# Reordering the first layer of a two-layer recurrent block: key factors in the value rows, fp32 score blocks, compressor columns in the signature product, scale and shift on VectorE

## Chip, core and metric

The kernel runs on one core of one Trainium2 chip. The metric is the device time of one execution in microseconds, given as the median of several runs. Profiled executions are told by their span, from the first to the last instruction of the core, and by their own device time, which is a little longer than the span.

## What is computed

The input is x, two sequences of 1024 tokens with 128 features. Two layers follow one another; each adds `s * silu(g)` to x, where s is a token mixer and g a feed-forward network, both fed by the layer-normalised rows `xn`.

```
xn = layernorm(x)
# layer 0, mixer: attention whose score is a KL divergence between softmaxed rows
logp = log_softmax(xn); p = exp(logp)
kl[i,j] = sum(p_i * logp_i) - p_i . logp_j
s = softmax(-kl) @ xn
# layer 0, feed-forward: pick one of 64 table rows per token
cluster = argmax(calibrate(xn @ cluster_sigs.T))          # 8 clusters
tile    = argmax(calibrate(xn @ sigs.T) within cluster)   # 8 of 64
h = gelu(xn @ w1 + b1); comp = tanh(h @ w2 + b2)          # 32, then 2 numbers
mag = relu(comp . W1[tile] + B1[tile]) . W2[tile] + B2[tile]
g = layernorm(xn + mag * directions[tile] * scale) * gamma + beta
x = x + s * silu(g)
# layer 1: retention with 16 heads, and 8 experts with 80 slots each
```

`calibrate` takes a sigmoid and interpolates in eight knots. Layer 1 is not touched by the change in what it computes.

## The kernel before

Tokens lie on the 128 partitions: 16 tiles of 128 tokens, four tiles are a quarter, eight a sequence (batch). One half, below, is a block of 512 queries (a quarter) of the attention; there are four halves, (0,0), (0,1), (1,0), (1,1). Each engine has its own instruction list, written out by hand, and the engines meet in semaphores only. An engine takes its list strictly in order: a wait holds up all that stands behind it. The eight PSUM banks are handed round by a table (`turns`): each name in it, such as `xnT0`, `sc1`, `S0.1.3` or `A7`, is one use of a bank, `free` waits until the use before it has been emptied, `filled` and `moved` wait for its products and for its copy.

Layer 0 goes like this.

- VectorE takes mean and variance of x by quarters (`quarter_stats`, L1034, with `tile_stats`, L1020), GpSimd the inverse square root (`inv_sqrt`, L379), VectorE normalises (`normalize`, L1028). ScalarE takes exp of the rows into `prob`, TensorE transposes the rows (L665) and ScalarE copies them to `xnT` (L469). VectorE sums the exponentials (L1070) and GpSimd divides (L396), giving p, which TensorE transposes as well (`pT`, copied at L494).
- Key factor: the score of a key needs the logarithm of its sum. ScalarE takes that logarithm (`lse`, L482), negates it (L484), and gives it as a bias to every attention exponential (L510). Its function tables have to be loaded anew for Ln, Gelu and Exp.
- Score blocks (`scores`, L703): keys x queries, 128x512. The first half uses one fp32 product (L711), the other three use three fp16 products (L716 to L718) of a high and a low part of both operands; GpSimd makes the parts (`split`, L398, lines L399 and L401).
- Value products (`values`, L722, line L731): for each query tile eight fp32 products over the key tiles, with 128 features and a column of ones, which gives the denominator. ScalarE copies the result to `s0` (`attention_copy`, L517).
- Selection: `signature_scores` (L671, line L676) multiplies each tile of `xnT` with 72 columns (64 signatures, 8 clusters), ScalarE copies to `sc` (L472). VectorE runs `calibrate` on the clusters (from L1081), picks the cluster, gathers its eight scores (`sel8`, L1111), calibrates again and writes a one-hot (`onehot`, L1114). ScalarE gives an exponential to each calibration (L477, L528). `pick_rows` (L735) transposes the one-hot (L665), VectorE copies it (`oneT`, L1122), and TensorE multiplies it with the table (L745).
- Compressor: `hidden` (L691, line L693), ScalarE's Gelu (L489), `component` (L695, line L699) in 16 small products between score blocks, Tanh (L537).
- Feed-forward rows: entropies (L1128), the spline (L1137 to L1144), rows y (L1148), statistics, and `y = (y - mean) * rstd` (L1154) on VectorE; times gamma and plus beta on GpSimd (L419, L420); SiLU on ScalarE (`ffn_silu`, L519).
- `residual` (L1174) combines s, the denominator and the SiLU'd rows by quarters (L1183) and adds to x. The new rows are normalised, quarters 0 and 1 on ScalarE (L552), 2 and 3 on VectorE (L1202), transposed, and layer 1 begins.

GpSimd also clears two rooms for layer 1 (`vexp`, L413 and L432) and builds a decay table (L435 to L437). SP issues all large loads. The 2 MB weight load `w1` waits for the last score block, since the fp16 parts lie in its room.

## Time and profile before

| | |
|---|---|
| median of 3 runs | 226.14 us (225.46 to 227.78) |
| profiled execution, device time | 225.54 us |
| profiled execution, span | 223.6 us |
| TensorE busy | 177.2 us (79% of the span) |
| VectorE busy | 150.8 us (67%) |
| ScalarE busy | 111.9 us (50%) |
| GpSimd busy | 69.7 us (31%) |
| mean granted TensorE clock | 0.907 |

In the rows, PE is TensorE's matmul and PEld its weight load, DVE is VectorE, ACT is ScalarE, POOL is GpSimd and SP the queue of SyncE. An fp32 matmul of the program shows as two records, an fp32 transpose as one, an fp16 matmul as one; where the text counts products it counts the program's. Times run from the start of the span.

### The profile page before, as it was taken

Reading aid. Unit: us, or ns where it says so; the run is one execution under the profiler, and the core shown is the slowest. Engines: PE = TensorE matmul, PEld = TensorE weight load, DVE = VectorE, ACT = ScalarE, POOL = GpSimd, SP = SyncE. Lnnn points to the kernel's source line nnn. Section 1 sums busy time; section 2 is a strip of 40 time slices with the busy share of each in tenths; the row PEclk is TensorE's granted clock in tenths of the full one; section 3 lists DMA queues with packets and bytes.
Section 4 is the critical chain, followed back from the end, with each engine's and each line's share of the span. In section 5 each row is a group of like instructions: output and inputs, shape, how many; then the busy total and the mean of one; then the engine's idle time right before and its main releaser. Section 6 shows DMA issues by size and latency. Waiting matters only on the chain.

```text
span 223.6 us, 5922 instructions
## 1 busy us (share of the span) xinstructions
PE 177.2 (79%) x2466; PEld 143.2 (64%) x2466; DVE 150.8 (67%) x438; ACT 111.9 (50%) x226; POOL 69.7 (31%) x76
## 2 busy tenths in 40 slices
PE   0288889999999999809949897898689778899750
PEld 0187323975689459809937786865578477789650
DVE  3884799899679684997686899935204558047275
ACT  2252887435361896134234979736940599322100
POOL 1448471910300395824093000004710000805110
PEclk9999999999999999965997879999659998599985
DMA  5739900000000007202011000000100000100336
GB/s 131 252 105 269 300 1 0 4 0 0 3 0 3 1 0 274 104 0 77 17 50 50 3 3 3 3 0 16 38 21 0 0 0 3 32 3 19 96 111 186
DMA packets 16314, 12.17 MB, mean 54 GB/s; under 512 B 2480, under 2 KB 13776, under 8 KB 16288
## 3 DMA queue, kind: packets, MB, share of 16 engines
q1 hardware_dynamic: 15216, 11.09, 16.4%
q0 software_dynamic: 512, 0.66, 1.1%
q8 instruction: 19, 0.31, 0.5%
q10 hardware_dynamic: 560, 0.05, 0.2%
q14 instruction: 7, 0.06, 0.1%
HBM read 8.33 MB, written 3.47 MB: 53 GB/s over the span
## 4 chain that ended last, share of the span: by engine, by line
PE 46%; DVE 19%; ACT 15%; POOL 8%; issue 8%; DMA 2%; SPq 0%; POOLq 0%; DVEq 0%; ACTq 0%
PE bank L843 6%; PE bank L731 6%; ACT xn L608 4%; PE bank L676 3%; PE bank L826 3%; PE bank L665 3%; PE bank L865 3%; PE bank L711 3%; POOL rstd L384 2%; PE bank L833 2%; PE bank L745 2%; DMA x<-in_L_attn_x 2%; DVE s L1183 2%; PE bank L891 2%; ACT xn L594 2%
## 5 line engine op out<-in xcount | busy, mean ns | idle before, releaser
L731 PE MATMUL bank<-xn,ebuf 128*128 128x129 f32 x256 | 32.3, 291 | 6.7 <-ACT s L517 6.7
L731 PEld LDWEIGHTS bank<-xn,ebuf 128*128 128x128 f32 x256 | 31.8, 206 | 7.3 <-ACT s L517 6.9
L510 ACT ACTIVATE ebuf<-bank,nlse 128x512 f32<-128x512 f32 x32 | 21.2, 687 | 6.9 <-PE bank L718 5.0
L449 POOL DMA_INDIRECT rows_g<-ebuf,idx_store x8 | 7.5, 933 | 36.7 <-ACT ebuf L614 34.9
L442 POOL DMA_INDIRECT ebuf<-rows_xn,idx_load x8 | 7.5, 938 | 35.9 <-DVE idx_store L1305 33.7
L383 POOL TENSOR_SCALAR veps<-mv 128x4 f32<-128x4 f32 (+1 forms) x10 | 2.9, 290 | 36.1 <-DVE mv L1025 30.5
L665 PE MATMUL bank<-cst,xn 128*128 128x128 f32 x36 | 7.3, 345 | 7.9 <-DVE xn L1031 4.1
L517 ACT ACTIVATE s<-bank 128x129 f32<-128x129 f32 x16 | 4.3, 274 | 17.3 <-PE bank L731 17.3
L936 PE MATMUL bank<-w,ebuf 128*80 128x128 f32 x64 | 9.9, 312 | 3.3 <-DVE ebuf L1356 1.5
L384 POOL TENSOR_TENSOR rstd<-veps,neghalf 128x4 f32<-128x4 f32 (+1 forms) x10 | 11.6, 1165 | 0.8
L936 PEld LDWEIGHTS bank<-w,ebuf 128*80 128x80 f32 x64 | 8.4, 174 | 4.6 <-DVE ebuf L1356 1.7
L665 PEld LDWEIGHTS bank<-cst,xn 128*128 128x128 f32 x36 | 5.3, 183 | 9.1 <-DVE xn L1031 4.7
L583 ACT ACTIVATE pT<-bank,cst 128x512 f32<-128x512 f32 x16 | 9.7, 685 | 2.9 <-PE bank L833 2.9
L843 PE MATMUL bank<-ebuf,pT 128*128 128x128 f32 x64 | 10.9, 345 | 0.2 <-issue 0.2
L568 ACT ACTIVATE oneT_room<-bank 128x512 f32<-128x512 f32 x4 | 2.4, 597 | 17.3 <-PE bank L865 17.2
L1250 DVE TENSOR_TENSOR ebuf<-bank,cst 128x512 f32<-128x512 f32 x16 | 10.4, 684 | 0.6 <-PE bank L843 0.4
L843 PEld LDWEIGHTS bank<-ebuf,pT 128*128 128x128 f32 x64 | 10.5, 258 | 0.5 <-issue 0.3
L863 PE MATMUL bank<-ebuf,xn 128*32 128x32 f32 x256 | 8.3, 221 | 2.8 <-issue 2.8
L608 ACT ACTIVATE hT_room<-sc 32x128 f32<-32x128 f32 x32 | 9.8, 306 | 0.3
L608 ACT ACTIVATE xn<-sc 32x128 f32<-32x128 f32 x32 | 9.8, 306 | 0.3
L928 PE MATMUL bank<-ebuf,w 128*128 128x80 f32 x64 | 8.0, 278 | 2.3 <-DVE ebuf L1348 1.8
L863 PEld LDWEIGHTS bank<-ebuf,xn 128*32 128x32 f32 x256 | 7.6, 130 | 3.2 <-issue 3.1
(231 smaller groups left out, 473.2 us busy)
## 6 DMA issues: line engine op xcount, KB each, us to landing
w<-in_L_ffn_w SPq DMA_DIRECT2D x1, 2048.0 KB, 8.2
x<-in_L_attn_x SPq DMA_DIRECT2D x4, 256.0 KB, 5.0
rows_g<-zeros SPq DMA_DIRECT2D x1, 1024.0 KB, 12.3
rows_xn<-xn SPq DMA_DIRECT2D x4, 256.0 KB, 2.3
picked_room<-rows_g SPq DMA_DIRECT2D x4, 256.0 KB, 4.1
cst<-in_consts SPq DMA_DIRECT2D x1, 772.5 KB, 6.9
out<-x SPq DMA_DIRECT2D x3, 256.0 KB, 2.3
b2r<-in_L_ffn_b SPq DMA_DIRECT2D x1, 320.0 KB, 3.2
```

What stands on the lines that cost most here:

```text
L384: pool.tensor_tensor(out_ap, veps[0:parts, 0:n], neghalf[0:parts, 0:n], ALU.pow).then_inc(rstd_ready, 1)
L442: pool.indirect_dma_start(xg[:, e, :], None, rows_xn2, bass.IndirectOffsetOnAxis(ap=idx_load[:, e:e + 1], axis=0))\
L510: act.activation(ebuf[:, half % 2, j, :], psum(f"S{b}.{h}.{j}")[:, :], ACT.Exp, bias=nlse[:, TB * b + j:TB * b + j + 1], scale=1.0 / PSCAL ...
L583: ins = act.activation(kexp[:, :, C * m:C * m + C], psum(f"KT{q}")[:, :].rearrange("p (c j) -> p c j", c=CQ), ACT.Copy, scale=K("mask_k")[ ...
L608: ins = act.activation(room[C * m:C * m + C, :, c, :, m, :], tiles[C * c:C * c + C, :, :, m, :], ACT.Copy)
L665: ins = pe.transpose(out_bank[0:src.shape[1], P * i:P * i + src.shape[0]], src, idt[0:src.shape[0], 0:src.shape[0]])
L731: ins = pe.matmul(ob[:, 0:D + 1], ebuf[:, half % 2, j, P * i:P * i + P], xn[:, TB * b + j, :], start=(j == 0), stop=(j == TB - 1))
L843: ins = pe.matmul(ob[:, at:at + P], kexp[:, c, :], qexp[q % 2][:, c, :], start=True, stop=True)
L863: ins = pe.matmul(ob[rows, cols], vexp[q % 2][:, c, rows], smask[:, c, g, :], start=True, stop=(cb == 0))
L928: ins = pe.matmul(ob[:, CAP * f:CAP * f + CAP], w1[:, e, P * f:P * f + P], xgT[:, e, :], start=True, stop=True)
L936: ins = pe.matmul(ob[0:CAP, D * (e % 2):D * (e % 2) + D], hb[:, e % 4, f, :], w2[:, e, f, :], start=(f == 0), stop=(f == FT - 1))
L1250: dve.tensor_tensor(smask[:, CT * k:CT * k + CT, :, :].rearrange("p c g i -> p c (g i)"), psum(name)[:, :].rearrange("p (c a) -> p c a", c ...
```

## The change

Layer 0 is rewritten in several places at once.

1. The key factor no longer goes through a logarithm. The attention exponential has no bias; instead the value rows are multiplied by the reciprocal of the key's sum of exponentials, on GpSimd (`weighted_rows`, into `xns`, which lies in the room of `w1`). The entropy is taken as a product and a sum of xn and p, and the sum of exponentials is multiplied in later (`nexp`).
2. All score blocks are one fp32 product. The fp16 parts and `split` go.
3. The compressor's 32 columns are appended to the 72 signature columns, so each tile has one product with 104 columns. VectorE copies the 32 columns out (`hpre`), TensorE transposes them once per quarter, ScalarE takes Gelu once over 128 partitions, and four products with a block-diagonal weight (128x8) give the components.
4. The order of every engine's list in layer 0 is new. The first two score blocks stand among the signature products.
5. `y * gamma + beta` is done on VectorE in two passes per tile. The spline and the rows are done per batch.
6. The rooms of layer 1 are cleared by DMAs from a tile of zeros, and the `w1` load waits for the last two value tiles.

```diff
-        parts = w1[:, :, :].rearrange("p e f -> p (e f)").bitcast(F16).rearrange("p (k n) -> p k n", k=4)
-        xn_hi, xn_lo, p_hi, p_lo = (parts[:, k, :] for k in range(4))
...
+        xns = w1[:, :, :].rearrange("p e f -> p (e f)")[:, 0:NT * (D + 1)].rearrange("p (t d) -> p t d", t=NT)
...
-            for j in (TB - 2, TB - 1):
-                filled(sp, f"S{NB - 1}.1.{j}")
+            filled(sp, "comp")
+            sp.dma_start(hT_room[:, :].rearrange("p (t d) -> p t d", d=D), bc(zeros[:, :].unsqueeze(1), [P, NT, D])).then_inc(v0_cleared, 16)
+            sp.wait_ge(xns_ready, NQ)
+            sp.wait_ge(negent_ready, 1)
+            sp.wait_ge(var_ready, NQ + NB)
+            sp.dma_start(xn_flat[:, 0:N].rearrange("p (t d) -> p t d", d=D), bc(zeros[:, :].unsqueeze(1), [P, NT, D])).then_inc(v1_cleared, 16)
+            for t in (NT - 2, NT - 1):
+                filled(sp, f"A{t}")
             sp.dma_start(w1[:, :, :], L1_ffn_w1.rearrange("e d f -> d e f")).then_inc(moe_in, 16)
...
+            def weighted_rows(q):
+
+                ts = quarter(q)
+                pool.tensor_tensor(xns[:, ts, :], xn[:, ts, :], bc(rsum[:, ts].unsqueeze(2), [P, QT, D + 1]), ALU.mult).then_inc(xns_ready, 1)
+
+            for q in (0, 1):
+                inv_sqrt(rstd[:, quarter(q)], mv[:, quarter(q), 1], QT)
+            probability(0)
+            for q in (2, 3):
+                inv_sqrt(rstd[:, quarter(q)], mv[:, quarter(q), 1], QT)
+            probability(1)
+            weighted_rows(0)
+            weighted_rows(1)
+            probability(2)
+            probability(3)
+            weighted_rows(2)
+            weighted_rows(3)
...
-                pool.wait_ge(yhat_ready, b + 1)
-                link(pool.tensor_tensor(y[:, ts, :], y[:, ts, :], bc(gamma[:, :].unsqueeze(1), [P, TB, D]), ALU.mult))
-                pool.tensor_tensor(y[:, ts, :], y[:, ts, :], bc(beta[:, :].unsqueeze(1), [P, TB, D]), ALU.add)\
-                    .then_inc(yaff_ready, 1)
...
+                if q == 1:
+                    pool.wait_ge(consts_in, 16)
+                    pool.wait_ge(x2_ready, 2)
+                    link(pool.memset(dtab, 0.0))
...
-                        pe.matmul(ob[:, :], xn_hi[:, keys], p_lo[:, queries], start=True, stop=False)
-                        pe.matmul(ob[:, :], xn_hi[:, keys], p_hi[:, queries], start=False, stop=False)
-                        done(pe.matmul(ob[:, :], xn_lo[:, keys], p_hi[:, queries], start=False, stop=True), name)
...
+                done(pe.matmul(ob[:, :], xnT[:, keys], pT[:, queries], start=True, stop=True), f"S{b}.{h}.{j}")
...
+                    ins = pe.matmul(ob[:, 8 * i:8 * i + 8], hT[:, P * i:P * i + P], cw2[:, :], start=True, stop=True)
...
+            for j in range(2, TB):
+                score(0, 0, j)
             probabilities(1)
+            values(0, 0)
+            hidden()
             probabilities(2)
             probabilities(3)
             pe.wait_ge(w_in, 16 * 9)
             transposes("wT", [wraw[:, j, :] for j in range(4)])
...
+            scores(0, 1)
+            values(0, 1, range(3))
+            components()
+            values(0, 1, range(3, QT))
+            pe.wait_ge(ffn_in, 16 * 9)
             pick_rows()
...
+            def entropies(ts):
+                link(dve.tensor_tensor(y[:, ts, :], xn[:, ts, 0:D], prob[:, ts, :], ALU.mult))
+                return dve.tensor_reduce(negent[:, ts], y[:, ts, :], AX.X, ALU.add)
...
+            def ffn_affine(b, n):
+
+                tr = range(TB * b, TB * b + TB)
+                dve.wait_ge(var_ready, n)
+                for t in tr:
+                    ins = dve.scalar_tensor_tensor(out=y[:, t, :], in0=y[:, t, :], scalar=mv[:, t, 0:1], in1=gamma[:, :],
+                                                   op0=ALU.subtract, op1=ALU.mult)
+                link(ins)
                 dve.wait_ge(rstd_ready, n)
                 for t in tr:
...
+            spline(0)
+            affine = [ffn_stats(0)]
+            spline(1)
+            ffn_affine(0, affine[0])
+            affine.append(ffn_stats(1))
+            ffn_affine(1, affine[1])
```

The orders of the lists show the move best. TensorE's list, from the program's start to the first value products (L665 and L670 are transposes, L676 and L682 signature products, L693 the hidden products, L711 and L713 fp32 score blocks). Before:

```order
L665 MATMUL bank<-cst,sig 128x64
L665 MATMUL bank<-cst,xn 128x128 x8
L676 MATMUL bank<-sigT,xnT 128x72 x4
L665 MATMUL bank<-cst,xn 128x128 x4
L676 MATMUL bank<-sigT,xnT 128x72 x4
L665 MATMUL bank<-cst,xn 128x128 x4
L676 MATMUL bank<-sigT,xnT 128x72 x8
L693 MATMUL bank<-xnT,cw 32x512 x2
L665 MATMUL bank<-cst,prob 128x128 x8
L693 MATMUL bank<-xnT,cw 32x512 x2
L711 MATMUL bank<-pT,xnT 128x512 x8
```

Now:

```order
L670 MATMUL bank<-cst,xn 128x128 x4
L670 MATMUL bank<-cst,sig 128x64
L670 MATMUL bank<-cst,xn 128x128 x4
L670 MATMUL bank<-cst,prob 128x128 x4
L713 MATMUL bank<-pT,xnT 128x512
L670 MATMUL bank<-cst,xn 128x128 x4
L682 MATMUL bank<-sigT,xnT 128x104 x4
L670 MATMUL bank<-cst,xn 128x128 x4
L682 MATMUL bank<-sigT,xnT 128x104 x4
L713 MATMUL bank<-pT,xnT 128x512
L682 MATMUL bank<-sigT,xnT 128x104 x8
L713 MATMUL bank<-pT,xnT 128x512 x6
```

The signatures' transpose and the first signature product have moved behind rows and a first score block, the hidden products are gone, and the second score block stands between signature products.

ScalarE's list at the end of layer 0, from the last sixteen attention exponentials to the normalisation of the new rows (`s` is the tile `s0` of value results, `y` the feed-forward rows, `xn` here the new rows). Before:

```order
L510 ACTIVATE ebuf<-bank,nlse 128x512 x16
L522 ACT_TABLE_LOAD
L522 ACTIVATE y<-y 128x1024
L517 ACTIVATE s<-bank 128x129 x4
L522 ACTIVATE y<-y 128x1024
L552 ACTIVATE xn<-x,nmean,rstd 128x128 x4
L517 ACTIVATE s<-bank 128x129 x2
L552 ACTIVATE xn<-x,nmean,rstd 128x128 x4
L517 ACTIVATE s<-bank 128x129 x2
```

Now:

```order
L482 ACTIVATE ebuf<-bank 128x512 x16
L518 ACTIVATE s<-bank 128x129
L523 ACT_TABLE_LOAD
L523 ACTIVATE y<-y 128x1024
L518 ACTIVATE s<-bank 128x129 x3
L523 ACTIVATE y<-y 128x1024
L518 ACTIVATE s<-bank 128x129 x3
L555 ACTIVATE xn<-x,nmean,rstd 128x128 x4
L518 ACTIVATE s<-bank 128x129
L555 ACTIVATE xn<-x,nmean,rstd 128x128 x4
```

Three of the last four copies have moved ahead of the first normalisation, and one copy ahead of the first SiLU.

VectorE's list from the table's transposed one-hot to the second batch's rows. Before, entropies of 16 tiles, one spline over all tiles (its eight instructions cut here), then batch 0:

```order
L1122 COPY oneT_room<-bank 64x512 x4
L1128 SCALAR_TENSOR_TENSOR xn,negent<-xn,lse,prob 128x128 x16
...
L1148 SCALAR_TENSOR_TENSOR y<-picked_room,row,xn 128x128 x8
L1022 BN_STATS stats<-y 128x6 x8
L1025 BN_AGGR mv<-stats 128x2 x8
L1154 TENSOR_SCALAR y<-y,mv,rstd 128x128 x8
L1148 SCALAR_TENSOR_TENSOR y<-picked_room,row,xn 128x128 x8
```

Now, with two splines (cut likewise):

```order
L1145 COPY oneT_room<-bank 64x512 x4
L1139 TENSOR_TENSOR y<-xn,prob 128x1536
L1140 TENSOR_REDUCE negent<-y 128x12
...
L1172 SCALAR_TENSOR_TENSOR y<-picked_room,row,xn 128x128 x8
L1024 BN_STATS stats<-y 128x6 x8
L1027 BN_AGGR mv<-stats 128x2 x8
...
L1182 SCALAR_TENSOR_TENSOR y<-y,mv,gamma 128x128 x8
L1187 SCALAR_TENSOR_TENSOR y<-y,rstd,beta 128x128 x8
L1172 SCALAR_TENSOR_TENSOR y<-picked_room,row,xn 128x128 x8
```

Eight TENSOR_SCALARs per batch have become sixteen SCALAR_TENSOR_TENSORs, and the second spline stands between a batch's statistics and its scaling.

## Rows read from the trace of the kernel before

**Rows 1.** Chain of waits in order of time: start us, us, what.
```profile
23.26 0.40 ACT small L477
...
39.93 7.15 PE bank L731 x64
...
101.00 6.70 PE bank L731 x32
...
113.58 3.02 DVE xn L1202 x4
```
**Rows 2.** Two windows: busy us of five engines, then granted clock, DMA share, GB/s.
```profile
98.00:100.00 2.00, 0.00 (x0) 0.00 (x0) 1.93 (x6) 0.86 (x3) 1.03 (x2) 0.50 0.00 0
108.00:110.00 2.00, 1.70 (x16) 1.50 (x14) 1.76 (x8) 1.09 (x2) 0.00 (x0) 1.00 0.00 0
```
**Rows 3.** Timeline of TensorE (PE): start us, us, engine, line, operation, tiles, count.
```profile
14.45 1.06 PE L665 MATMUL bank<-cst,xn 128*128 128x128 f32 x4
...
19.06 3.66 PE L676 MATMUL bank<-sigT,xnT 128*128 128x72 f32 x16 [1.08 <-ACT sc L472]
...
32.15 5.79 PE L711 MATMUL bank<-pT,xnT 128*128 128x512 f32 x12 [0.85 <-ACT ebuf L510]
...
47.65 0.60 PE L699 MATMUL bank<-cw,hT_room 32*128 32x2 f32 x4
...
57.19 1.06 PE L665 MATMUL bank<-cst,onehot 128*64 128x128 f32 x8
...
59.74 6.07 PE L745 MATMUL bank<-table,oneT_room 64*128 64x193 f32 x32
```
**Rows 4.** Timeline of ScalarE (ACT).
```profile
23.68 1.28 ACT L482 ACT_TABLE_LOAD   x1
...
38.57 1.07 ACT L494 ACTIVATE pT<-bank 128x512 f32<-128x512 f32 x2
...
73.90 10.34 ACT L510 ACTIVATE ebuf<-bank,nlse 128x512 f32<-128x512 f32 x16 [0.43 <-PE bank L718]
```
**Rows 5.** Timeline of VectorE (DVE), the two calibrations.
```profile
31.15 1.49 DVE L1093 TENSOR_TENSOR cal_a<-oneT_room,knots 128x896 f32<-128x896 f32 x1
...
37.74 2.04 DVE L1111 TENSOR_REDUCE sel<-cal_a 128x128 f32<-128x1024 f32 x1
...
50.05 1.09 DVE L1093 TENSOR_TENSOR cal_a<-oneT_room,knots 128x896 f32<-128x896 f32 x1
```
**Rows 6.** Timeline of VectorE, feed-forward rows and residuals.
```profile
57.85 2.69 DVE L1122 COPY oneT_room<-bank 64x512 f32<-64x512 f32 x4 [0.36 <-PE bank L665]
...
67.23 0.42 DVE L1139 TENSOR_TENSOR spl<-spl 128x256 f32<-128x256 f32 x1
...
69.55 2.19 DVE L1148 SCALAR_TENSOR_TENSOR y<-picked_room,row,xn 128x128 f32<-128x128 f32 x8
71.78 1.65 DVE L1022 BATCH_NORM_STATS2 stats<-y 128x6 f32<-128x128 f32 x8
73.46 0.64 DVE L1025 BATCH_NORM_AGGREGATE mv<-stats 128x2 f32<-128x6 f32 x8
...
91.82 3.32 DVE L1183 SCALAR_TENSOR_TENSOR s<-s,ratio,y 128x128 f32<-128x128 f32 x4
...
97.90 1.14 DVE L1183 SCALAR_TENSOR_TENSOR s<-s,ratio,y 128x128 f32<-128x128 f32 x4
...
101.81 1.14 DVE L1183 SCALAR_TENSOR_TENSOR s<-s,ratio,y 128x128 f32<-128x128 f32 x4
```
**Rows 7.** Timeline of GpSimd (POOL).
```profile
17.47 4.03 POOL L396 TENSOR_TENSOR prob<-prob,rsum 128x512 f32<-128x512 f32 x4 [2.75 <-DVE rsum L1071]
...
91.84 2.36 POOL L420 TENSOR_TENSOR y<-y,beta 128x1024 f32<-128x1024 f32 x1
...
113.60 1.80 POOL L432 MEMSET xn<- 128x2048 f32 x1
...
116.54 2.86 POOL L436 TENSOR_SCALAR s<-s,cst 128x1024 f32<-128x1024 f32 x1
```

More of the change, by code:

```diff
@@ L23 @@
 EPS = 1e-5
-PSCALE = 2.0 ** 15
 NTILES, TPC = 64, 8
@@ L722, in values, with hidden, components @@
-            def values(b, h):
+            def hidden():
+                ob = free(pe, "hid")
+                pe.wait_ge(hpre_ready, NQ)
+                for q in range(NQ):
+                    ins = pe.transpose(ob[:, P * q:P * q + P], hpre[:, P * q:P * q + P], idt)
+                done(ins, "hid")
+            def components():
+                ob = free(pe, "comp")
+                moved(pe, "hid")
+                pe.wait_ge(hidden_in, 16 * 8)
+                for i in range(QT):
+                    ins = pe.matmul(ob[:, 8 * i:8 * i + 8], hT[:, P * i:P * i + P], cw2[:, :], start=True, stop=True)
+                done(ins, "comp")
```

343 lines of the change are left out of this document (162 added, 181 removed).

## Prediction

> **What bounds the kernel now.** I read the chain of waits first, then each engine's timeline around its links, then the busy time by stage. The kernel has two parts joined at one point: the last quarter of the second layer's normalised rows, written by VectorE at 113.58 for 3.02 us, so at 116.60 [rows 1]. Call it the gate. Everything behind it (116.60 to 223.6) is untouched in its operations, so the change is worth what it moves the gate. Up to the gate the reader should see four stretches. The start, to the exponential that opens VectorE's selection (23.26 + 0.40 = 23.66). ScalarE then loads tables one after another, 1.28 us each [rows 4], before the attention exponentials begin. TensorE works without a gap from the first value product (39.93, 7.15 us for 32 products, [rows 1]) to about 94. Last, TensorE stands still until 101.00 and then needs 6.70 us for 16 value products, where 32 took 7.15 [rows 1]. It waited for PSUM banks: ScalarE had to copy them out, and was itself waiting in order behind the feed-forward branch (VectorE, GpSimd, ScalarE in turn). In that hole the granted clock is 0.50, that is 1.2 GHz; around 108 it is 1.00, 2.4 GHz [rows 2]. So the hole costs twice, and its cause is the feed-forward chain.
>
> **The change, part by part.** All times are in the profiled execution.
>
> *Start, to the selection exponential.* PE now does transposes, a probability transpose and a score block before the signature products, and VectorE copies the transposed signatures only after the third quarter's normalisation. Laying the durations of the trace along the new orders I get: probabilities of quarter 0 scaled at 13.1 (1.0 us each on GpSimd, [rows 7]), first score block 14.9 to 16.6, signature columns ready 17.4. The signature products before took 3.66 us for 8, 0.46 each, and four transposes took 1.06 us, where eight take 1.06 us at 57.19 [rows 3]. The page prints 1.00 for both; the durations say that TensorE ran at 1.2 GHz then. A product now has 104 columns instead of 72, which I take at 0.43, bounds 0.22 (the value product) and 0.46. From 17.6: four products 1.7, four transposes 0.9, four products 1.7, a score block, eight products. All at 1.2 GHz it ends at 27.0, all at 2.4 GHz after 21.9 at 24.6; I take 25.7, since TensorE is dense from 14.9. Then a copy of 416 columns (0.5; 0.55 is the 512-column copy of [rows 4]) and the 0.4 us exponential, with hand-overs: **27.0**, against 23.66. Bounds 25.7 and 28.5. The three table loads of this stretch go; two come back at 51 and 68, where TensorE has other work.
>
> *Calibrations.* The first lasts to the end of the 2.04 us reduction at 37.74, 39.78, so 16.1 us [rows 5]. GpSimd ran fp16 splits beside it, which are gone: the 896-element product took 1.49 there and 1.09 in the second calibration. I take 15.7: its result is there at 42.75. ScalarE stands waiting for it, since it has to do the second exponential (0.4), the copies of quarter 3's probabilities and of the weights (1.07 for two of that size, [rows 4]) and one short copy (0.3) before the first exponential of the second half (0.7): that ends at 45.3. The first value products, now starting at 32, ended at 39, so TensorE has two blocks done and waits about 1.4 us. The second calibration, if it takes what the first does, has its one-hot ready near 59, when TensorE asks.
>
> *Score blocks.* Six remain behind that exponential. An fp32 block with two banks costs 5.79 / 6 = 0.97 [rows 3]: 5.8, so 51.1. (Three fp16 passes ran at 10.34 / 16 = 0.65 per block, [rows 4]. Over 24 blocks fp32 costs up to 24 x 0.32 = 7.7 us more of TensorE, against four hidden products and 12 component products removed. In the second sequence TensorE has slack, below.) Then 32 value products 7.15 and, between them, four component products at 0.60 / 2 = 0.30, taken as 1.1: **59.35**.
>
> *Rows of the table.* First one-hot quarter 0.6 after that, 59.95; four copies on VectorE, 2.69 [rows 6]: 62.65; the entropies of twelve tiles, a product and a sum of 1536 elements each. 896 elements take 1.09, so 1.75 to 1.87 each; taken 3.6: 66.25. Folding the key factors (four scalings of 516 columns on GpSimd, about 1.0 each) is done near 27, ahead of any value product: nothing.
>
> *Feed-forward branch, now all on VectorE.* Two splines on half the tiles: eight instructions, the 256-element ones 0.42 before, at half size 0.3: 2.3 each, 4.6 in all. Rows, statistics, aggregates 2.19 + 1.65 + 0.64 and gaps: 4.55, twice 9.1. Scale and shift: 32 instructions at 2.19 / 8 = 0.274 [rows 6]: 8.8. GpSimd's inverse root hides under the other batch's spline or the first pass. Sum 22.5, and 0.2 for the folded factor: 88.95. The first residual products follow 0.6 later, at 89.5, and stood at 91.82 before [rows 6], so the branch alone gives 2.3. More goes behind it, where GpSimd's large passes fell on the residual: those four products took 3.32 us beside a 2.36 us GpSimd pass, and 1.14 without [rows 6, 7].
>
> *Residuals.* Quarter to quarter 101.81 - 97.90 = 3.91 [rows 6]; two of 3.91, two without the negated mean of 3.8: 15.4, all back to back, since TensorE now ends by 98: the sixteen picks, 6.07 us [rows 3], are done near 68, sixteen blocks at 0.97 or less take 15.5, and 64 value products 14.3; the last residual asks at 100.5. 104.35. ScalarE's order now empties seven of the last eight banks ahead of the normalisation, so the hole before 101.00 and its slow clock go. GpSimd's decay table (a memset and a 2.86 us TENSOR_SCALAR, [rows 7]) moves from behind the last inverse root to beside the third residual. Here the trace shows what it may cost: the last normalisation took 3.02 us for four instructions beside a memset of 1.80, where this size takes 1.1, 1.9 more. Bounds 0 and 2.9; taken 2.0: 106.35. Inverse root and last normalisation 2.8: **109.15**.
>
> This is a place for a rule. The Trainium skill (SBUF — State Buffer, "Who interferes with whom") says that VectorE instructions with two SBUF inputs block fully against a GpSimd instruction that reads SBUF, and which issues first decides. The trace agrees (3.32 against 1.14). By the rule the decay table's 2.86 us could be lost whole, and the sum would be 0.9 higher; and it speaks against GpSimd's scalings beside VectorE at 17 to 26.
>
> **Sum.** Gate 109.15 against 116.60: 7.45 us earlier. 225.54 - 7.45 = 218.1 for the profiled execution; that stood 0.6 under the median of 226.14, so 218.7.
>
> The zero fills of the value spreads become two 1 MB DMAs on SP's queue, issued near 58 and 85 and needed only behind the gate: nothing. The 2 MB weight load waits now for the last value tiles (98 instead of 83); the row stores stand behind it. Both are needed after the slots are known, over 40 us later: nothing.
>
> **The rivals.**
> *A, the clock rises late.* The narrow signature products were still slow up to 22.7 [rows 3]. If it stays at 1.2 GHz until the eighth score block, the start ends at 28.5 and six blocks cost 0.85 more each; value products and the second half follow 4.2 us later than summed: 223.0. Chance 0.13.
> *B, the free case.* The clock rises with the first blocks (-1.3), GpSimd never blocks (-2.0), the component products cost half (-0.5), calibration undisturbed (-0.4): 214.5. Chance 0.17.
> *C, ScalarE stuck again.* It takes SiLU of batch 0 between the first and second copy of the last eight. The shifted rows are ready at 79.8 by my sum, SiLU takes a table load and as much as two 512-column copies, 2.4, and the second copy is due between 85.5 and 87: slack 3 to 5. If VectorE loses 6 us in all (blocked more often than I see), TensorE halts, the clock falls, as in [rows 2]: 224.7. Chance 0.08.
> *D, slower.* TensorE's fp32 work at 1.2 GHz through the whole first half: beyond A the first value products take 7.15 more, then eight blocks up to 6.8 more. The place is TensorE from 22 to 50, the price up to 18 us. It decides from where work at 1.2 GHz costs 7.5 us more than summed, that is once the first value products are slow too: 218.7 + 4.3 + 7.15 = 230.2. Against it: the value products at 39.93 run at 0.22 each, and the 512-column blocks at 32.15 at under 1 us. Chance 0.04.
> The forecast has 0.58.
>
> **Range and chances.** A measurement of this kernel tells about 1%, 2.3 us, from no change. Low end: the start 1.3, the decay table 2.0, and 1.5 for how the clock falls in the second layer, with B's small terms: about 213.5. High end: 1.5 + 0.9 + 1.5 reaches 222.6, and A with a little beyond 224. Faster by over 1%: forecast, A and B, 0.88, less a part for A's upper edge: 0.86. Within 1%: 0.09. Slower: 0.05.
>
> **What would show it.** The selection exponential at 26 to 28.5; a TensorE wait of 1 to 2 us before the third block of the second half; the eight table picks ending near 68; no GpSimd instruction over 2 us between 30 and 90; VectorE without a wait from 60 to 104; TensorE's value products ending by 98 with no hole of 6 us ahead; the last normalised quarter near 109. Wrong it is if VectorE waits for TensorE late in the first layer, if the score blocks at 25 to 31 take 1.7 us, or if the stretch behind the gate is not 107 us long.

## The result, and the profile after

The changed kernel takes 218.88 us (median of 4 runs, 217.26 to 220.22), the kernel before beside it 226.96 us (4 runs, 225.46 to 228.54). The ratio is 0.964, 95% interval 0.9534 to 0.9746: faster by 3.6%. Run again later, the changed kernel took 217.16 us (216.68 to 217.76), ratio 0.9591 (0.9529 to 0.9654). The forecast was 218.7 us. Executions of one kernel differ by up to some 3 us here, and the comparisons leave disturbed ones out; of a run whose profile was among its longest I read only the part up to the gate.

The profiled execution took 220.22 us, span 218.3, against 225.54 and 223.6. VectorE, the gate's engine:

```profile
16.28 0.22 DVE L1065 COPY sigT<-bank 128x64 f32<-128x64 f32 x1
17.08 3.40 DVE L1033 TENSOR_SCALAR xn<-x,mv,rstd 128x128 f32<-128x128 f32 x4
...
28.07 0.21 DVE L1097 TENSOR_SCALAR small<-small 128x128 f32<-128x128 f32 x1
...
98.01 0.69 DVE L1218 TENSOR_TENSOR x<-x,s 128x512 f32<-128x512 f32 x1
98.73 0.87 DVE L1024 BATCH_NORM_STATS2 stats<-x 128x6 f32<-128x128 f32 x4
...
99.94 0.22 DVE L1210 TENSOR_TENSOR ratio<-s,nexp 128x4 f32<-128x4 f32 x1
...
100.60 1.14 DVE L1215 SCALAR_TENSOR_TENSOR s<-s,ratio,y 128x128 f32<-128x128 f32 x4
...
105.34 1.12 DVE L1234 TENSOR_SCALAR xn<-x,mv,rstd 128x128 f32<-128x128 f32 x4 [0.52 <-POOL rstd L388]
```

The last line is the gate: 105.34 + 1.12 = 106.46, where [rows 1] had 116.60. TensorE, where in the kernel before the hole of 6.75 us stood ahead of the last 16 value products:

```profile
15.28 2.07 PE L713 MATMUL bank<-pT,xnT 128*128 128x512 f32 x2 [0.69 <-ACT pT L475]
17.15 1.06 PE L670 MATMUL bank<-cst,xn 128*128 128x128 f32 x4
18.00 1.88 PE L682 MATMUL bank<-sigT,xnT 128*128 128x104 f32 x8
20.54 1.11 PE L670 MATMUL bank<-cst,xn 128*128 128x128 f32 x4 [0.66 <-DVE xn L1033]
21.44 1.88 PE L682 MATMUL bank<-sigT,xnT 128*128 128x104 f32 x8
23.11 1.91 PE L713 MATMUL bank<-pT,xnT 128*128 128x512 f32 x2
24.86 1.93 PE L682 MATMUL bank<-sigT,xnT 128*128 128x104 f32 x16
```

A record is half a product of fp32 here, so eight records are four products: 1.88 us in the rows at 18.00 and 21.44, while eight products take 1.93 us from 24.86 on. By these durations TensorE went from 1.2 to 2.4 GHz at about 24.7. The hole itself is gone: in that timeline sixteen blocks stand as one row of 14.00 us from 67.69 and all 64 last value products as one of 14.46 us from 81.53. GpSimd:

```profile
17.10 1.04 POOL L400 TENSOR_TENSOR prob<-prob,rsum 128x512 f32<-128x512 f32 x1
18.09 2.05 POOL L405 TENSOR_TENSOR w<-xn,rsum 128x516 f32<-128x516 f32 x2
...
72.79 0.39 POOL L387 TENSOR_SCALAR veps<-mv 128x8 f32<-128x8 f32 x1 [44.73 <-DVE mv L1027]
```

From 28 to 72 it does nothing; the splits are gone, and so is what they cost the calibrations. Against the prediction's own steps:

| step | predicted | measured |
|---|---|---|
| selection exponential ends | 27.0 | 27.77 |
| first calibration's result | 42.75 | 43.33 |
| first exponential of the second half ends | 45.3 | 45.5 |
| score blocks done | 51.1 | 51.3 |
| value and component products done | 59.35 | 59.16 |
| four one-hot copies end | 62.65 | 62.48 |
| last residual, decay table left out | 104.35 | 103.79 |
| the same with the decay table | 106.35 | 103.79 |
| gate | 109.15 | 106.46 |
| from the gate to the end | 107.0 | 111.84 (109.35 when run again) |

So the sum is right by 0.6 us in its long part; two terms are off, of opposite sign: the decay table cost nothing, and the stretch behind the gate grew. The gate itself came 2.7 us before the forecast.

### The profile page after: what moved, and what is told of

The parts are those of the page before. It is cut to its first block, busy times and chain, and to the rows that moved or that the text cites. A ratio compares the mean times of both kernels' runs of the same rounds, so it can differ in the third digit from the quotient of the medians.

```text
span 218.3 us, 5815 instructions
## 1 busy us (share of the span) xinstructions
PE 175.4 (80%) x2414; PEld 141.0 (65%) x2414; DVE 151.2 (69%) x439; ACT 106.2 (49%) x220; POOL 44.5 (20%) x61
## 4 chain that ended last, share of the span: by engine, by line
DVE 37%; PE 35%; ACT 11%; issue 8%; POOL 4%; DMA 2%; SPq 0%; DVEq 0%; POOLq 0%; ACTq 0%
PE bank L845 6%; ACT xn L613 4%; DVE stats L1024 3%; PE bank L713 3%; PE bank L729 3%; PE bank L867 3%; DVE xn L1033 3%; DMA x<-in_L_attn_x 2%; ACT xn L599 2%; DVE s L1215 2%; PE bank L835 2%; PE bank L893 2%; DVE y L1172 2%; PE bank L828 2%; DVE y L1187 2%
## 5 line engine op out<-in xcount | busy, mean ns | idle before, releaser
L713 PE MATMUL bank<-pT,xnT 128*128 128x512 f32 x64 | 31.1, 633 | 1.5 <-ACT ebuf L482 0.8
L729 PEld LDWEIGHTS bank<-w,ebuf 128*128 128x128 f32 x256 | 29.1, 191 | 1.9 <-issue 1.9
L729 PE MATMUL bank<-w,ebuf 128*128 128x129 f32 x256 | 29.4, 275 | 0.8 <-issue 0.8
L482 ACT ACTIVATE ebuf<-bank 128x512 f32<-128x512 f32 x32 | 18.7, 595 | 10.5 <-PE bank L713 10.5
L713 PEld LDWEIGHTS bank<-pT,xnT 128*128 128x128 f32 x64 | 11.6, 198 | 16.4 <-issue 10.0
L670 PE MATMUL bank<-cst,xn 128*128 128x128 f32 x36 | 7.9, 360 | 14.5 <-DVE xn L1033 10.7
L670 PEld LDWEIGHTS bank<-cst,xn 128*128 128x128 f32 x36 | 5.3, 179 | 16.9 <-issue 10.4
L938 PE MATMUL bank<-w,ebuf 128*80 128x128 f32 x64 | 9.2, 297 | 4.5 <-DVE ebuf L1397 3.2
L938 PEld LDWEIGHTS bank<-w,ebuf 128*80 128x80 f32 x64 | 7.7, 162 | 6.3 <-DVE ebuf L1397 3.4
L930 PE MATMUL bank<-ebuf,w 128*128 128x80 f32 x64 | 9.7, 315 | 2.3 <-DVE ebuf L1389 1.8
L867 PE MATMUL bank<-xn,prob 128*32 128x32 f32 x256 | 9.1, 244 | 2.8 <-issue 2.8
L930 PEld LDWEIGHTS bank<-ebuf,w 128*128 128x128 f32 x64 | 9.2, 226 | 2.7 <-DVE ebuf L1389 2.1
L867 PEld LDWEIGHTS bank<-xn,prob 128*32 128x32 f32 x256 | 8.5, 168 | 3.1 <-issue 3.1
L828 PE MATMUL bank<-sc,y 32*32 32x32 f32 x512 | 7.0, 204 | 3.7 <-issue 3.3
```

The source lines that it names most:

```text
L482: act.activation(ebuf[:, half % 2, j, :], psum(f"S{b}.{h}.{j}")[:, :], ACT.Exp).then_inc(bank_emptied[turn[f"S{b}.{h}.{j}"][0]], 1)
L670: ins = pe.transpose(out_bank[0:src.shape[1], P * i:P * i + src.shape[0]], src, idt[0:src.shape[0], 0:src.shape[0]])
L713: done(pe.matmul(ob[:, :], xnT[:, keys], pT[:, queries], start=True, stop=True), f"S{b}.{h}.{j}")
L729: ins = pe.matmul(ob[:, 0:D + 1], ebuf[:, half % 2, j, P * i:P * i + P], xns[:, TB * b + j, :], start=(j == 0), stop=(j == TB - 1))
L828: ins = pe.matmul(ob[cols, C * t:C * t + C], kd[b][rows, t, cols], vtok[rows, t, cols], start=True, stop=True, tile_position=(C * c, C * g))
L867: ins = pe.matmul(ob[rows, cols], state[:, :, cb - 1], qexp[q % 2][:, c, rows], start=False, stop=True)
```

## The experiments

| kernel | time, us (range) | ratio to before, 95% | gate | one-hot to gate | behind it |
|---|---|---|---|---|---|
| before | 226.96 (225.46 to 228.54) | | 116.60 | 59.4 | 107.0 |
| changed | 218.88 (217.26 to 220.22) | 0.9534 to 0.9746 | 106.46 | 47.3 | 111.8 |
| e1 before, scale and shift moved | 220.0 (217.96 to 220.72) | 0.9527 to 0.9712 | 108.98 | 50.8 | 109.4 |
| e2 changed, scale and shift back | 222.8 (221.12 to 226.81) | 0.9644 to 0.984 | 110.70 | 51.1 | |
| e3 before, ScalarE's new order | 222.15 (219.97 to 222.96) | 0.9616 to 0.9806 | 113.80 | 56.2 | 106.9 |
| e4 changed, ScalarE's old order | 220.63 (220.11 to 221.82) | 0.9588 to 0.974 | 107.20 | 49.3 | 112.7 |
| e5 before, fp32 blocks | 231.62 (230.96 to 233.28) | 1.0167 to 1.033 | 119.24 | 59.2 | 110.6 |
| e6 changed, weighted rows late | 221.96 (216.4 to 223.57) | none (one run left) | 107.79 | 47.3 | |
| e7 changed, two-input decay table | 220.99 (219.54 to 222.91) | 0.9675 to 0.9813 | 107.29 | 48.2 | |
| e8 changed, again | 217.16 (216.68 to 217.76) | 0.9529 to 0.9654 | 106.35 | 47.3 | 109.35 |
| e9 changed, exponentials ahead | 218.5 (215.73 to 219.66) | 0.9604 to 0.9739 | 104.64 | 47.3 | 109.2 |
| e10 e9 and a shorter start | 218.98 (217.5 to 219.87) | 0.9623 to 0.9744 | 105.53 | 47.3 | 110.6 |
| e11 e1 and e3 together | 217.68 (216.64 to 218.91) | 0.9576 to 0.9698 | 108.17 | 50.3 | 107.1 |

The times were taken in several sessions, so each ratio is to the kernel before of its own session. The column "one-hot to gate" counts from the first one-hot transposes (57.19 before, 59.16 changed). It leaves out what differs in the start from one profile to the next, whatever the edit: the first transposes of rows begin at 8.94 in the kernel before and at 9.91 in e1, and the clock rises at different times (e4 and e9, below). What an edit itself does ahead of that point is not in this column (e5, e6, e9, e10).

**e1: scale and shift on VectorE, alone.** In the kernel before, GpSimd's two passes are dropped and VectorE does the two of the change:

```diff
-                link(pool.tensor_tensor(y[:, ts, :], y[:, ts, :], bc(gamma[:, :].unsqueeze(1), [P, TB, D]), ALU.mult))
-                pool.tensor_tensor(y[:, ts, :], y[:, ts, :], bc(beta[:, :].unsqueeze(1), [P, TB, D]), ALU.add)
...
+                    ins = dve.scalar_tensor_tensor(out=y[:, t, :], in0=y[:, t, :], scalar=mv[:, t, 0:1], in1=gamma[:, :],
+                                                   op0=ALU.subtract, op1=ALU.mult)
...
+                    ins = dve.scalar_tensor_tensor(out=y[:, t, :], in0=y[:, t, :], scalar=rstd[:, t:t + 1], in1=beta[:, :],
+                                                   op0=ALU.mult, op1=ALU.add)
```

> The kernel before with one part of the change: y * gamma + beta in two VectorE passes, GpSimd's two large passes gone. My theory: the feed-forward branch is what closed TensorE's hole and what set the gate (end of the last normalised quarter, 116.6 before, 106.5 in the changed kernel). Then this part alone brings the gate to 105 to 109, although the start, the table loads and the score blocks are as before: VectorE runs from 66.4 through two batches (22 us with two passes each) to 88, four residual quarters of 3.9 to 103, and inverse root and normalisation 2.8. Time 217 to 220. Rival (the early score blocks and the removed table loads carry the gain): gate not ahead of 113, time over 222.

The gate came at 108.98, 7.6 us earlier (8.6 from the one-hot on), and the time fell to 220.0: within the noise this one edit is worth the whole change. The wait ahead of the last value products, in TensorE's timeline of this kernel:

```profile
96.23 3.85 PE L726 MATMUL bank<-xn,ebuf 128*128 128x129 f32 x32 [0.98 <-ACT s L512]
```

0.98 us of the 6.75 are left, and the products run at 2.4 GHz (3.85 us, 6.70 before): the hole had been the feed-forward branch, as the prediction said.

**e2: the reverse.** The changed kernel with the two passes on GpSimd again (the lines of e1 with + and - exchanged).

> The changed kernel with scale and shift back on GpSimd, all else kept. My theory: VectorE's residuals meet GpSimd's two passes of 2.4 us again and wait 3 to 4 us, SiLU of batch 1 comes near 93 and holds back a bank copy for 1 us; gate near 110, 3 to 4 us later than in the changed kernel. Rival (the rest of the change carries the gain): gate within 1 us of 106.5.

The gate is 4.2 us later, 110.70; 0.5 of this stood already in the start, 3.8 lie behind the one-hot, as expected. VectorE's timeline, GpSimd's and ScalarE's beside it:

```profile
89.07 2.00 DVE L1212 TENSOR_TENSOR ratio<-ratio,nexp 128x4 f32<-128x4 f32 x1
91.11 3.30 DVE L1215 SCALAR_TENSOR_TENSOR s<-s,ratio,y 128x128 f32<-128x128 f32 x4
```

```profile
77.80 4.17 POOL L426 TENSOR_TENSOR y<-y,gamma 128x1024 f32<-128x1024 f32 x1 [2.39 <-DVE y L1188]
...
91.13 2.34 POOL L427 TENSOR_TENSOR y<-y,beta 128x1024 f32<-128x1024 f32 x1
```

```profile
93.51 1.06 ACT L529 ACTIVATE y<-y 128x1024 f32<-128x1024 f32 x1 [3.87 <-POOL y L427]
```

The two VectorE steps take 0.16 and 1.14 us in the changed kernel; beside GpSimd's passes they lose 4.0 us, the size of the whole delay. ScalarE stands 3.87 us for the second pass, and the copies behind it in its order stand too, but VectorE does not wait for one of them here. The passes are slow beside VectorE, too: the first of batch 0 took 4.17 us, the one of batch 1 2.36.

**e3 and e4: ScalarE's order at the end of the first layer, alone and undone.** e3 puts this into the kernel before, e4 takes it out of the changed one:

```diff
-            ffn_silu(0)
...
-            attention_copy(2)
+            attention_copy(2, range(1))
+            ffn_silu(0)
+            attention_copy(2, range(1, QT))
             ffn_silu(1)
-            normalize2(0)
-            attention_copy(3, range(2))
-            normalize2(1)
-            attention_copy(3, range(2, QT))
+            attention_copy(3, range(3))
+            normalize2(0)
+            attention_copy(3, range(3, QT))
+            normalize2(1)
```

> The kernel before with only ScalarE's order at the end of layer 0 changed to the new one (bank copies ahead of the first normalisation). My theory: it closes most of TensorE's 6.75 us hole (1 to 1.5 us stay, behind the second SiLU) and the slow clock goes with it, but VectorE's residuals set the gate then: they end 3 us earlier, gate 113 to 114, time 222 to 224. Rival (the hole is the whole story): gate near 109 and time under 219.

> The changed kernel with ScalarE's old order at the end of layer 0. My theory: the hole comes back with 3 to 4 us, since the copies stand behind the first normalisation, but the last tile is copied near 100 and VectorE asks for it at 99.9, so the gate moves by under 1.5 us; time within 2 us of the changed kernel's. Rival (the order is needed for the gain): gate later by 4 us or more, clock at 0.5 in the hole.

e3 came as expected: alone the order gives 2.8 us of gate (3.2 from the one-hot on). e4's gate is only 0.7 us later, but its first half ran ahead: the clock rose early in this execution, and the one-hot transposes began at 57.91, 1.25 us before the changed kernel's. From the one-hot on the old order costs 2.0 us, more than the 1.5 I had allowed. TensorE's timeline, e3 and then e4:

```profile
95.94 3.84 PE L732 MATMUL bank<-xn,ebuf 128*128 128x129 f32 x32 [1.25 <-ACT s L517]
```

```profile
94.85 5.34 PE L728 MATMUL bank<-w,ebuf 128*128 128x129 f32 x32 [3.69 <-ACT s L518]
```

In e4 a hole of 3.69 us comes back, with slow products behind it. VectorE feels it in one place, ahead of its last residual:

```profile
100.60 0.16 DVE L1209 TENSOR_TENSOR ratio<-s,nexp 128x4 f32<-128x4 f32 x1 [1.84 <-ACT s L518]
```

It waits 1.84 us for ScalarE's copy of the last bank, where in the kernel before it waited 3.11. I had expected no such wait: the copy was to be there when VectorE asked. Both edits close the same hole, so their gains don't add: from the one-hot on 8.6 and 3.2 us alone, 9.1 together (e11).

**e5: fp32 blocks, alone.** In the kernel before, one product for the three, and no splits on GpSimd:

```diff
...
-                        pe.matmul(ob[:, :], xn_hi[:, keys], p_lo[:, queries], start=True, stop=False)
-                        pe.matmul(ob[:, :], xn_hi[:, keys], p_hi[:, queries], start=False, stop=False)
-                        done(pe.matmul(ob[:, :], xn_lo[:, keys], p_hi[:, queries], start=False, stop=True), name)
+                    done(pe.matmul(ob[:, :], xnT[:, keys], pT[:, queries], start=True, stop=True), name)
```

> The kernel before, with its 24 three-product score blocks each replaced by one fp32 product, and the splits on GpSimd removed with them. Theory: a block costs TensorE 0.87 us in the place of 0.65, +1.7 us over the eight blocks of the second half, which stand right ahead of the one-hot transposes, and +3.4 us over the last sixteen, which the hole of 6.75 us ahead of the last value products takes in (it shrinks to some 3). The gate (end of the last normalised quarter) then comes 1 to 2 us later than 116.6, and the calibrations' steps that the splits slowed (0.90 and 0.77 us for 0.23, 1.93 for 1.09) are back at their short durations without moving it. Time 227 to 229. Rival: all 5 us of added TensorE work show: gate over 120. Other rival: the splits had held up VectorE on the path: gate under 116.

```profile
75.87 13.90 PE L703 MATMUL bank<-pT,xnT 128*128 128x512 f32 x32
89.61 10.90 PE L716 MATMUL bank<-xn,ebuf 128*128 128x129 f32 x96
103.84 6.50 PE L716 MATMUL bank<-xn,ebuf 128*128 128x129 f32 x32 [3.33 <-ACT s L511]
```

These rows are TensorE's. Sixteen blocks take 13.90 us (0.87 each) where they took 10.34, and the hole shrinks from 6.75 to 3.33, as expected; but the gate is 2.6 us later where I had 1 to 2, and the time is 2.5% longer, 231.62. This part of the change costs. Of the 2.6 us, 0.4 stood already in the first transposes (9.35 for 8.94); the rest arises in the second half, where a block with its component products now takes 1.59 us in the place of 1.29, and nothing is added behind the one-hot. My expectation of 227 to 229 was too low, since it left the stretch behind the gate at 107 (it was 110.6).

**e6: GpSimd's weighted rows later in the start.**

```diff
-            weighted_rows(0)
-            weighted_rows(1)
             probability(2)
             probability(3)
+            weighted_rows(0)
+            weighted_rows(1)
             weighted_rows(2)
```

> The changed kernel, with GpSimd's weighted rows of the first two quarters issued behind the probabilities of the last. Theory: what stretched the fourth normalisation from 1.1 to 3.40 us was GpSimd's products beside it (one of probabilities, two of weighted rows, 17.1 to 20.1); with the weighted rows gone from there it takes at most 2.2 us, the rows of the last quarter, the selection exponential and the gate come 0.5 to 1.3 us earlier (gate 105.2 to 106.0). Weighted rows now run 26 to 30 beside the first calibration and can give up to 1 us back there. Rival: the normalisation waits for something else (its operands, the signature's steps): its duration stays near 3.4 us.

The cause was borne out and the gain was not there. VectorE's timeline:

```profile
17.40 1.91 DVE L1033 TENSOR_SCALAR xn<-x,mv,rstd 128x128 f32<-128x128 f32 x4
...
26.36 1.08 DVE L1097 TENSOR_SCALAR small<-small 128x128 f32<-128x128 f32 x1
27.47 0.95 DVE L1098 RECIPROCAL small<-small 128x128 f32<-128x128 f32 x1
28.46 0.99 DVE L1099 TENSOR_SCALAR small<-small 128x128 f32<-128x128 f32 x1
```

The normalisation fell from 3.40 to 1.91 us, but the moved rows (4.06 us on GpSimd from 25.31) made two steps of the calibration 1.08 and 0.99 where they take 0.21 and 0.23; its result is at 43.21, against 43.33. TensorE meanwhile was ahead and stood, as its own row says:

```profile
45.50 7.12 PE L713 MATMUL bank<-pT,xnT 128*128 128x512 f32 x12 [2.73 <-ACT ebuf L482]
```

After 2.73 us of standing the next six blocks took 7.12 us, at a granted clock of 0.78; in the changed kernel, after 0.77, they took 5.68 at 1.00. Windows of these blocks, e6 and then the changed kernel:

```profile
45.50:52.60 7.10, 7.10 (x14) 2.87 (x15) 6.86 (x8) 3.43 (x6) 0.00 (x0) 0.78 0.00 0
```

```profile
45.60:51.30 5.70, 5.70 (x14) 2.30 (x15) 5.50 (x7) 3.43 (x6) 0.00 (x0) 1.00 0.00 0
```

The columns are the window, its length, the busy time (and count) of PE, PEld, DVE, ACT and POOL, then TensorE's granted clock, the DMA share and GB/s. The 1.4 us are the whole delay of the gate (107.79). An earlier TensorE gained nothing here: it only waited longer at the same place, then worked at the lower clock. This is one profile, but the last 16 value products tell the same: behind halts of 0.98, 1.25 and 1.89 us (e1, e3, e2) they took 3.84 or 3.85 us, behind 3.33, 3.69 and 6.75 us (e5, e4, before) 6.50, 5.34 and 6.70. That TensorE was ahead in e6 has two reasons: it had no wait for the fourth normalisation, and its clock rose earlier than in the changed kernel.

**e7: the decay table with two inputs.**

```diff
-                    link(pool.tensor_scalar(dtab, dtab, K("gamma_c"), None, ALU.add))
+                    link(pool.tensor_tensor(dtab, dtab, bc(K("gamma_c"), [P, C * CB]), ALU.add))
```

> The changed kernel, with GpSimd's decay table made by a product form of two inputs (table plus a broadcast column) in the place of the one with a scalar. Theory: GpSimd operations with one input and a scalar column leave VectorE's two-input operations alone, which is why the 2.0 us that I had put on this table were not there; one with two inputs does hold them up: the last residual's steps beside it take 1.5 to 3 us more, gate 108 to 109.5. Rival: VectorE only was not slowed because its own steps there are of the accumulating or scalar kind, whatever GpSimd runs: gate stays at 106.5 within 0.5.

The product form itself is quicker, 1.89 us for 2.86 (98.95 to 100.84 on GpSimd). On VectorE:

```profile
98.67 0.87 DVE L1024 BATCH_NORM_STATS2 stats<-x 128x6 f32<-128x128 f32 x4
99.58 0.38 DVE L1027 BATCH_NORM_AGGREGATE mv<-stats 128x2 f32<-128x6 f32 x4
99.87 0.98 DVE L1210 TENSOR_TENSOR ratio<-s,nexp 128x4 f32<-128x4 f32 x1
```

A product of four columns takes 0.98 us, where the changed kernel had 0.22, until GpSimd is done, and the gate is 0.8 later, 107.29. The mechanism is there, the size was half of the least I expected: the table ended before the larger two-input step at 101.3 began. The rival (nothing moves) falls.

**e8: the changed kernel once more.**

> The changed kernel once more, unchanged. The gate should come at 106.5 within 0.7 as in its first profile. If the 111.8 us behind it are a matter of where the chip's 1.2 GHz stretches fall, they differ from one profile to the next by over 1 us (its own timed runs differ by 3 us); if they belong to the changed instructions of the second layer's start, they are 111.8 again within 0.5.

The gate came within 0.11 us of the first profile, the end 2.5 us earlier. Windows of 10 us behind the gate, columns as in e6; the first profile, then this one:

```profile
146.40:156.40 10.00, 6.08 (x327) 5.63 (x327) 1.32 (x2) 6.13 (x19) 5.44 (x6) 0.57 0.14 32
156.40:166.40 10.00, 8.63 (x67) 8.33 (x64) 3.87 (x5) 2.75 (x4) 0.00 (x0) 0.84 0.01 3
166.40:176.40 10.00, 8.25 (x39) 5.72 (x39) 4.30 (x11) 6.88 (x14) 0.00 (x0) 0.74 0.00 0
...
186.40:196.40 10.00, 7.74 (x165) 7.25 (x164) 3.25 (x10) 2.42 (x3) 1.83 (x4) 0.83 0.04 12
```

```profile
146.40:156.40 10.00, 6.02 (x326) 5.58 (x327) 1.30 (x2) 6.12 (x19) 5.44 (x6) 0.56 0.13 34
156.40:166.40 10.00, 8.75 (x68) 8.40 (x61) 3.40 (x5) 1.88 (x2) 0.00 (x0) 0.76 0.00 0
166.40:176.40 10.00, 8.13 (x59) 6.74 (x60) 4.95 (x14) 8.57 (x19) 0.00 (x0) 1.00 0.01 2
...
186.40:196.40 10.00, 7.74 (x178) 7.30 (x172) 5.14 (x12) 2.51 (x3) 2.18 (x4) 1.00 0.03 8
```

Up to 156 the two agree to 0.1 us and 0.01 of clock. Then they part, with the same instructions: from 156 on the second has the lower clock (0.76 for 0.84), from 166 on the first (0.74 for 1.00, and 0.83 for 1.00 behind 186). Groups of these two profiles behind the gate, first and again:

```profile
L930 PE MATMUL bank<-ebuf,w 128*128 128x80 f32 x64 | 9.7, 315 | 2.3 <-DVE ebuf L1389 1.8 <-DVE ebuf L1383 0.5
L938 PE MATMUL bank<-w,ebuf 128*80 128x128 f32 x64 | 9.2, 297 | 4.5 <-DVE ebuf L1397 3.2 <-DVE cal_a L1283 0.8 <-ACT ebuf L624 0.5
```

```profile
L938 PE MATMUL bank<-w,ebuf 128*80 128x128 f32 x64 | 8.3, 278 | 5.2 <-DVE ebuf L1397 3.2 <-ACT ebuf L624 1.2 <-DVE cal_a L1283 0.8
L930 PE MATMUL bank<-ebuf,w 128*128 128x80 f32 x64 | 8.0, 278 | 2.3 <-DVE ebuf L1389 1.8 <-DVE ebuf L1383 0.5
```

The expert products of L930 take 9.7 and 8.0 us, those of L938 9.2 and 8.3. Products of L845 went the other way (9.7 and 11.1), so the groups show where the clock fell, and the two gates and spans what it cost.

**e9: exponentials ahead of the copies.**

```diff
             selection_exp(sel8[:, :, :])
+            attention_exp(0, 1, 0)
+            attention_exp(0, 1, 1)
             probability_copy(3)
```

> The changed kernel, with ScalarE's first two exponentials of the second half right behind the selection exponential, ahead of the copy of the last probabilities and the two weight copies. Theory: TensorE's wait ahead of its third block (0.77 us in the first profile of the changed kernel, 0.83 in the second) is ScalarE's 1.3 us of copies that stand between the selection exponential (ends 43.7) and these exponentials; they now start at 43.8, TensorE has no wait, the one-hot transposes come 0.7 to 0.9 us earlier and the gate is at 105.5 to 105.8. Rival: the wait moves to a bank that the copies free (probabilities or weights), and the gate stays at 106.4. If TensorE's clock falls there, the gate comes later than 107, as in the run with the late weighted rows, where a wait of 2.73 us stood in this place.

```profile
41.22 3.73 PE L716 MATMUL bank<-pT,xnT 128*128 128x512 f32 x8
45.68 3.77 PE L716 MATMUL bank<-pT,xnT 128*128 128x512 f32 x8 [0.74 <-ACT ebuf L482]
```

Four blocks now run without a halt, and the halt of 0.74 us stands ahead of the fifth in the place of the third, behind the same copies. The rival held in part: the wait moved. The gate is 104.64, but mostly not for that reason. In this execution TensorE's signature products were at the short duration from 21.4 on (eight records in 1.04 us, 1.88 in the changed kernel's row), with the same work before them, and the first-half blocks ended 1.6 us earlier (30.32 for 31.93 in e8). The fair comparison is e4, which has the old order in this place and had the early clock too: the two first calibrations end 0.1 us apart (42.07 in e4, 41.99), the one-hot transposes begin 0.6 us apart (57.91, 57.34), and e4 halts for 1.17 us ahead of its third block. That makes some 0.5 us for the edit, where 0.7 to 0.9 were expected. The time is not distinguishable from the changed kernel's.

**e10: the second score block behind the signature products as well,** with its exponential, and the last two column copies behind the calibration. TensorE's part of the edit:

```diff
             signature_scores(1)
-            score(0, 0, 1)
             signature_scores(2)
             signature_scores(3)
-            for j in range(2, TB):
+            for j in range(1, TB):
```

> The changed kernel with the exponentials ahead as in the run before this one, and besides the second score block and its exponential moved behind the signature products, and the last two copies of the compressor columns behind the first calibration. Theory: the selection exponential ends some 1.0 us earlier (26.8), the calibration's first step at 27.0 in the place of 28.0, its result at 42.3; with the exponentials ahead the gate comes 0.7 to 1.8 us earlier than 106.4 (104.6 to 105.7), time 0.5 to 1.5 us under the changed kernel's. Rival: GpSimd's products at 24 to 28, which slow the two-input and copy steps beside them, now fall on the calibration's first steps and take the gain back (result of the calibration again at 43.2), as the run with the late weighted rows did.

The calibration began at 26.09, as early as in e9 (26.08), although this execution's first transposes were 0.3 us later. Its result came at 42.35, as expected, and 0.4 us later than in e9: one of its steps met GpSimd (0.97 us; in e9 it was the first step, 0.88), and the two column copies now stand ahead of the gather of scores:

```profile
26.09 0.23 DVE L1095 TENSOR_SCALAR small<-small 128x128 f32<-128x128 f32 x1 [1.11 <-ACT small L491]
26.35 0.95 DVE L1096 RECIPROCAL small<-small 128x128 f32<-128x128 f32 x1
27.34 0.97 DVE L1097 TENSOR_SCALAR small<-small 128x128 f32<-128x128 f32 x1
```

The gate, 105.53, lies in the range expected, but the clock had risen early here as well; against e9 it is 0.9 later, since the block that was moved now stands ahead of the value products, which begin at 32.61 for 31.71. There is no gain in time. The rival's sign, a calibration result at 43.2 again, was not there: what takes the gain is TensorE's list.

**e11: scale and shift, and ScalarE's order, nothing else.** The edits of e1 and e3 together in the kernel before.

> The kernel before with scale and shift on VectorE and ScalarE's new order at the end, and nothing else of the change: three-product fp16 blocks, splits, old start. Theory: the rest of the change (new start, fp32 blocks, folded factors, compressor columns) was worth only some 2 us of gate beside the moved scale and shift: gate 107.5 to 108.9, time within 1% of the changed kernel's, 217.5 to 220.5. Rival: the fp32 blocks' +2.6 us of gate (measured alone) stands in the changed kernel too and is only just paid by its start, so that this kernel reaches a gate under 106.4 and is the faster one.

The gate is at 108.17 and the time 217.68 us: the theory's numbers. The two small edits give what the whole change gives. All the rest moves the gate by 1.7 us (108.17 to 106.46), of which nothing is seen in the time. And these 1.7 us are not the start's. VectorE's row of e11 and GpSimd's beside it:

```profile
105.16 3.01 DVE L1204 TENSOR_SCALAR xn<-x,mv,rstd 128x128 f32<-128x128 f32 x4 [0.68 <-POOL rstd L384]
```

```profile
105.18 1.80 POOL L427 MEMSET xn<- 128x2048 f32 x1
```

The last normalisation begins 0.2 us ahead of the changed kernel's (105.34) and takes 1.9 us more. It takes 3.01 us in all five profiles that clear layer 1's room on GpSimd (before, e1, e3, e5, e11) and 1.11 or 1.12 in all eight where a DMA does it. The start with its fp32 blocks makes the one-hot 1.3 us later (59.16 for 57.83), and the feed-forward branch, up to the first residual products, is 1.1 us shorter. No run moves the clearing alone.

## Why the prediction was right

*What bounds the kernel.* Right, and shown both ways: the feed-forward branch was the hole's cause (e1 closes it, e2 brings 3.8 us back), and the new order on ScalarE covers the same hole (e3, e4). The prediction took the two apart rightly in kind, but gave the branch "alone 2.3" and found the rest in GpSimd's passes beside the residual and in the hole; e1 shows all of these go with one edit, since all hang on those two passes.

*Start.* 27.0 summed, 27.8 found. The step that failed is that GpSimd's products ("about 1.0 each", counted as hidden but for a warning by the rule) fell on the fourth normalisation: 3.40 us for 1.09. e6 shows the cause. It cost 0.66 us of TensorE's waiting.

*Score blocks.* 0.97 was taken, 0.87 to 0.95 measured. That fp32 costs TensorE and is hidden at the end was right, but on the second half's eight blocks it is on the path: e5 makes it +2.6 us of gate alone, 2.2 without its later start. In the changed kernel the component products no longer stand between those blocks, which should pay for most of it; that was not tried apart.

*Decay table.* The term that was wrong: 2.0 us taken, 0 measured, in both profiles. I had its price from a normalisation beside a memset [rows 1, 7], another pair of operations. In the changed kernel the memset (97.97 to 98.92) falls on a sum of two inputs, 0.69 us as ever, and the TENSOR_SCALAR (99.03 to 101.89) on the steps from 99.94 to 102, none longer than 0.06 us over its usual duration. By the Trainium skill (SBUF — State Buffer, "Who interferes with whom") VectorE's two-input steps should have been blocked by this instruction, which reads SBUF. The trace does not agree for GpSimd's TENSOR_SCALAR (0 of 2.86 us; nor was it GpSimd that stood, for the same instruction took 2.87 us in e4, where VectorE was idle over most of it) and does for its TENSOR_TENSOR (e7: 0.76 us on a product of four columns).

*Last normalisation.* The prediction took 2.8 us for it and the inverse root, 2.67 were measured. In this it took the 1.9 us that the kernel before loses to the memset as gone, without saying so; the rows at e11 show that they are gone, and that they are most of what the change gains beyond e1 and e3.

*Behind the gate.* The prediction said it would be wrong if this stretch were not 107 us long. It was 111.84 and 109.35. e8 shows that 2.5 us of that come and go between two executions of one kernel, whose granted clock differs from 156 on. The other 2.3 us are open: e3 and e11 have 106.9 and 107.1, e1 109.4, e5 110.6, each with the same second layer, and each profiled once. That it is the clock again is argued from e8, not shown. Against it stands that no profile of the changed kernel or its variants in the table is under 109.2, while three of the five that go back to the kernel before are at 107; a part that belongs to the change is not ruled out. It is why 10.1 us of gate gave 8.1 us of time (226.96 to 218.88), and 9.2 us when run again.

The forecast thus came out at 218.7 for two reasons: a sum right to 0.6 us, and two errors, -2.0 and +2.3 to +4.8, that offset each other. That it met 218.88 to 0.2 us is luck; its gate was 2.7 us late. Rival A (the clock rises late) describes the start in part: the clock rose at about 24.7, and between 19 and 21.5 in e4, e6, e9 and e10. Rival C's wait of ScalarE stayed harmless. D was not seen.

## What to carry to other kernels

Look for the pass that a whole chain hangs on: here two GpSimd passes of 2.4 us each held ScalarE in order, through it PSUM banks and TensorE, and slowed VectorE beside them; moving them alone gave, within the noise, the time that the whole change gave, and a restructured start bought nothing more that could be measured. When a profile is compared with another, count from a point behind the start: two of the gates above mislead by over 1 us because the clock had risen earlier. When two edits close the same hole, try them apart. And price a collision of VectorE and GpSimd by the very pair of operations that will meet, not by the nearest slow row.
